# Attention: a new order of every engine's round, and the row of maxima sent by ScalarE from SBUF

### What is the reference?

```python
def _layernorm(x, axis=-1, eps=1e-05):
    m = jnp.mean(x, axis=axis, keepdims=True)
    v = jnp.var(x, axis=axis, keepdims=True)
    return (x - m) / jnp.sqrt(v + eps)
...
    def _L0_attn_ref(x, W_qkv, b_qkv, W_o, b_o):
        ...
        qkv = x @ W_qkv.T + b_qkv
        qkv = qkv.reshape(b, t, 3, N_HEADS, D_HEAD)
        Q, K, V = jnp.moveaxis(qkv, 2, 0)
        Q = Q.transpose(0, 2, 1, 3)
        K = K.transpose(0, 2, 1, 3)
        V = V.transpose(0, 2, 1, 3)
        scores = jnp.einsum('bhqd,bhkd->bhqk', Q, K) / np.sqrt(D_HEAD)
        causal = jnp.triu(jnp.full((t, t), -jnp.inf, dtype=scores.dtype), k=1)
        attn = jax.nn.softmax(scores + causal, axis=-1)
        O = jnp.einsum('bhqk,bhkd->bhqd', attn, V)
        O = O.transpose(0, 2, 1, 3).reshape(b, t, d)
        return O @ W_o.T + b_o
...
    x = x + _L0_attn_ref(_layernorm(x, axis=-1), L0_attn_W_qkv, L0_attn_b_qkv, L0_attn_W_o, L0_attn_b_o)
    x = x + _L0_ffn_ref(_layernorm(x, axis=-1), L0_ffn_w_router, ...)
    x = x + _L1_attn_ref(_layernorm(x, axis=-1), L1_attn_in_w, ...)
    x = x + _L1_ffn_ref(_layernorm(x, axis=-1), L1_ffn_gate_w, ...)
```

### What was edited?

The row of maxima goes from shiftT in SBUF straight into Qs, in one transfer that ScalarE issues; the DRAM buffer shift_rows and its semaphores are gone. Half 1 is sent behind exponential 1 and the copy of the last outputs, half 0 behind exponential 11, near the end of ScalarE's round. The first side job of TensorE's round after the values is now the transposition of half 1. The projection of queries and keys stands behind the last shifted scores, between weighings 1 and 2, which both move to the end. On SyncE the table store now stands ahead of the store of xT. VectorE's norm for the router (norm2) has one tile ahead of reduction 0 and one behind it, and the first stage's norm stands behind reductions 6 and 8. On GpSimd all four steps of the split come behind the last cut, with the output bias last. Each small job is now a function of its own, with the same instructions as before. Functions not shown below are such moves.

```diff
@@ -87,7 +87,6 @@
     k_parts = [nc.dram_tensor(f"k_parts{i}", [NPIECE, P, T], BF16).ap() for i in range(NBUF)]
@@ -112,7 +111,6 @@
     stack_in = [sem(ctx, f"stack_in{i}") for i in range(NBUF)]
@@ -162,8 +160,8 @@
             eng.wait_ge(s, value)
 
 
-    SIDE = [("v", B), ("shift1", C), ("x2T", R), ("oT", E), ("logits", R), ("onT", E), ("x1T", A),
-            ("shift0", B), ("qk", A), ("proj", E)]
+    SIDE = [("v", B), ("shift1", C), ("x2T", R), ("oT", E), ("logits", R),
+            ("onT", E), ("shift0", B), ("proj", E), ("x1T", A), ("qk", A)]
...
@@ -203,20 +201,6 @@
 
 
     def sync_program(sp):
-        def send_shift(j, c, lag, half):
-
-            b, p, n = seq(j, c, lag)
-            heads = slice(half * HALF, (half + 1) * HALF)
-            side_data(sp, j, c, f"shift{half}")
-            sp.dma_start(shift_rows[p][heads, :].rearrange("h (t k) -> (h t) k", t=TPB), shiftT[:, half, :]
-                         ).then_inc(shift_out[half], 16)
-            wait_alone(sp, shift_out[half], 16 * b + 16)
-            sp.dma_start(Qs[p][SHIFT_ROW:SHIFT_ROW + 1, heads, :].rearrange("p h t -> p (h t)"),
-                         shift_rows[p][heads, :].rearrange("(o h) t -> o (h t)", o=1)
-                         ).then_inc(shift_in[half][p], 16)
-
-
-
         wait_alone(sp, env.consts, env.CONSTS)
         for i in range(NBUF):
             for which, stack in enumerate((Ks[i], Qs[i])):
@@ -225,8 +209,6 @@
                              ).then_inc(masks_in, 16)
 
         def iteration(j, c):
-            if on(j, c, C):
-                send_shift(j, c, C, 1)
             if on(j, c, L):
@@ -247,15 +229,13 @@
                              w.zeros_bf[:, :]).then_inc(stack_in[p], 16)
             if on(j, c, R):
                 b, p, n = seq(j, c, R)
-                side_data(sp, j, c, "x2T")
-                sp.dma_start(xT[:, bass.ds(b * T, T)], xn2T[:, :]).then_inc(xT_out, 16)
-            if on(j, c, B):
-                send_shift(j, c, B, 0)
-            if on(j, c, R):
-                b, p, n = seq(j, c, R)
                 wait_alone(sp, score_done, b + 1)
                 sp.dma_start(env.table0[bass.ds(b * T, T), :].rearrange("(t p) d -> p t d", p=P),
                              xn2[:, :, :]).then_inc(table_out, 16)
+            if on(j, c, R):
+                b, p, n = seq(j, c, R)
+                side_data(sp, j, c, "x2T")
+                sp.dma_start(xT[:, bass.ds(b * T, T)], xn2T[:, :]).then_inc(xT_out, 16)
             if on(j, c, A):
                 b, p, n = seq(j, c, A)
@@ -347,81 +335,130 @@
                                             skip_group_check=True)
             last.then_inc(pv_done, 1)
 
...
         def iteration(j, c):
...
-                    shifted_scores(j, c, i)
-                if i in (5, 8, 11) and on(j, c, C):
-                    weigh(j, c, C, (i - 5) // 3)
+            project_values(j, c)
+            transpose_shift(j, c, C, 1)
+            scores(j, c, 0)
+            shifted_scores(j, c, 0)
+            scores(j, c, 1)
+            shifted_scores(j, c, 1)
+            weigh(j, c, E, 3)
+            scores(j, c, 2)
+            shifted_scores(j, c, 2)
+            scores(j, c, 3)
+            transpose_norm2(j, c)
+            transpose_outputs(j, c)
+            shifted_scores(j, c, 3)
+            scores(j, c, 4)
+            router(j, c)
+            shifted_scores(j, c, 4)
+            scores(j, c, 5)
+            shifted_scores(j, c, 5)
+            transpose_weighed(j, c)
+            scores(j, c, 6)
+            shifted_scores(j, c, 6)
+            scores(j, c, 7)
+            weigh(j, c, C, 0)
+            shifted_scores(j, c, 7)
+            scores(j, c, 8)
+            shifted_scores(j, c, 8)
+            transpose_shift(j, c, B, 0)
+            scores(j, c, 9)
+            shifted_scores(j, c, 9)
+            scores(j, c, 10)
+            project_outputs(j, c)
+            shifted_scores(j, c, 10)
+            transpose_norm1(j, c)
+            scores(j, c, 11)
+            shifted_scores(j, c, 11)
+            weigh(j, c, C, 1)
+            project_queries_keys(j, c)
+            weigh(j, c, C, 2)
@@ -430,18 +467,35 @@
         env.weights_wait(act)
 
         def copy_shift(j, c, lag, half):
+            if not on(j, c, lag):
+                return
             b, p, n = seq(j, c, lag)
             src, drained = side_full(act, j, c, f"shift{half}")
             if on(j, c, lag - 1):
-                act.wait_ge(shift_out[half], 16 * b)
+                _, pp, pn = seq(j, c, lag - 1)
+                wait_alone(act, shift_in[half][pp], 16 * pn + 16)
             nc.scalar.activation(shiftT[:, half, :], src[0:H, 0:P], ACT.Copy).then_inc(drained, 1)
 
+        def send_shift(j, c, lag, half):
+            if not on(j, c, lag):
+                return
+
+            b, p, n = seq(j, c, lag)
+            side_data(act, j, c, f"shift{half}")
+            heads = slice(half * HALF, (half + 1) * HALF)
+            act.dma_start(Qs[p][SHIFT_ROW:SHIFT_ROW + 1, heads, :].rearrange("p h t -> p (h t)"),
+                          shiftT[:, half, :]).then_inc(shift_in[half][p], 16)
+
...
         def iteration(j, c):
...
+            copy_shift(j, c, C, 1)
+            exponentials(j, c, 0)
+            exponentials(j, c, 1)
+            copy_outputs(j, c, E, 1)
+            send_shift(j, c, C, 1)
+            exponentials(j, c, 2)
+            copy_norm2(j, c)
+            exponentials(j, c, 3)
+            exponentials(j, c, 4)
+            exponentials(j, c, 5)
+            copy_weighed(j, c)
+            exponentials(j, c, 6)
+            exponentials(j, c, 7)
+            copy_shift(j, c, B, 0)
+            exponentials(j, c, 8)
+            score_decay(j, c)
+            exponentials(j, c, 9)
+            exponentials(j, c, 10)
+            copy_norm1(j, c)
+            exponentials(j, c, 11)
+            send_shift(j, c, B, 0)
+            copy_outputs(j, c, C, 0)
+            copy_queries_keys(j, c)
...
     def vector_program(dve):
...
         def iteration(j, c):
...
+            stats1(j, c)
+            norm2(j, c, 0)
+            reduce_scores(j, c, 0)
+            norm2(j, c, 1)
+            add_value_bias(j, c)
+            reduce_scores(j, c, 1)
+            reduce_scores(j, c, 2)
+            mean1(j, c)
+            invert_sums(j, c)
+            weighed(j, c)
+            reduce_scores(j, c, 3)
+            reduce_scores(j, c, 4)
+            reduce_scores(j, c, 5)
+            keep_logits(j, c)
+            reduce_scores(j, c, 6)
+            norm1(j, c, 0)
+            reduce_scores(j, c, 7)
+            reduce_scores(j, c, 8)
+            norm1(j, c, 1)
+            one_and_decay(j, c)
+            add_residual(j, c)
+            stats2(j, c)
+            score(j, c)
+            mean2(j, c)
+            reduce_scores(j, c, 9)
+            reduce_scores(j, c, 10)
+            reduce_scores(j, c, 11)
...
@@ -606,17 +765,27 @@
-        def cut(j, c, g):
-
+        def cut(j, c, g, part):
+            if not on(j, c, C):
+                return
             b, p, n = seq(j, c, C)
-            first = probs[g][:, 0:GH * T].rearrange("p (h q) -> p h q", h=GH)[:, :, 0:P]
-            second = probs[g][:, GH * T:].rearrange("p (h q) -> p h q", h=GH)
-            for part, tile in enumerate((first, second)):
-                wait_alone(pool, exp_done, UNITS * b + 3 * g + 2 + part)
-                nc.gpsimd.affine_select(out=tile, in_=tile, compare_op=ALU.is_ge, fill=0.0, base=0,
-                                        pattern=[[0, GH], [1, P]], channel_multiplier=-1).then_inc(cut_done, 1)
+            tile = probs[g][:, GH * T * part:GH * T + GH * P * part].rearrange("p (h q) -> p h q", h=GH)[:, :, 0:P]
+            wait_alone(pool, exp_done, UNITS * b + 3 * g + 2 + part)
+            nc.gpsimd.affine_select(out=tile, in_=tile, compare_op=ALU.is_ge, fill=0.0, base=0,
+                                    pattern=[[0, GH], [1, P]], channel_multiplier=-1).then_inc(cut_done, 1)
+
...
+        def add_output_bias(j, c):
+            if not on(j, c, A):
+                return
+            b, p, n = seq(j, c, A)
+            wait_alone(pool, ln1_out, 2 * b + 2)
+            rows = X[:, bass.ds(2 * b, TPB), :]
+            nc.gpsimd.tensor_tensor(rows, rows, w.bo[:, :].rearrange("p (t d) -> p t d", t=TPB), ALU.add
+                                    ).then_inc(bo_added, 1)
 
...
@@ -636,31 +805,21 @@
             ins.then_inc(split_step, 1)
 
         def iteration(j, c):
...
+            cut(j, c, 0, 0)
+            cut(j, c, 0, 1)
+            inverse_deviation(j, c, A, 0, ln1_stat, ln1_var, ln1_rstd)
+            cut(j, c, 1, 0)
+            cut(j, c, 1, 1)
+            cut(j, c, 2, 0)
+            cut(j, c, 2, 1)
+            cut(j, c, 3, 0)
+            cut(j, c, 3, 1)
+            inverse_deviation(j, c, E, 1, ln2_stat, ln2_var, ln2_rstd)
+            split(j, c, 0)
+            split(j, c, 1)
+            split(j, c, 2)
```

(195 more changed lines are left out.)

202 lines of the change are left out of this document (59 added, 143 removed).

### What does the profiler show before the change?

One profiled execution on the slowest core, in us unless ns is written; L12 is line 12 of the kernel. 1 busy time (PEld: TensorE's weight loads), 2 busy tenths in 40 slices (PEclk: granted clock), 3 DMA queues, 4 the chain that ended last, 5 costly groups with the idle time before them and its releaser, 6 DMA issues. The chain is left out here.

```text
span 1495.9 us, 33447 instructions
## 1 busy us (share of the span) xinstructions
PE 1184.5 (79%) x9397; PEld 892.3 (60%) x9399; DVE 962.4 (64%) x2795; ACT 598.9 (40%) x1399; POOL 731.7 (49%) x947
## 2 busy tenths in 40 slices
PE   1688888888888888699899967888885268999871
PEld 1466666666666665366566635766665167888640
DVE  3576677767677775766466635788866595677533
ACT  0255555555555555111244412444452104555310
POOL 4465666666566664001255347654321005555376
PEclk9999899999899999899999968999998558999995
DMA  9544455454555442600133311021000002335325
GB/s 200 125 116 108 114 121 121 108 124 109 117 121 116 110 122 56 241 24 11 28 84 79 69 41 29 22 51 29 15 16 15 29 0 55 79 75 74 61 53 154
DMA packets 120801, 120.55 MB, mean 81 GB/s; under 512 B 21088, under 2 KB 108608, under 8 KB 115744
## 3 DMA queue, kind: packets, MB, share of 16 engines
q1 hardware_dynamic: 111200, 99.84, 26.4%
q0 software_dynamic: 9536, 19.90, 7.3%
HBM read 72.63 MB, written 41.03 MB: 76 GB/s over the span
## 5 line engine op out<-in xcount | busy, mean ns | idle before, releaser
L587 DVE TENSOR_REDUCE neg_max<-s 128x2 f32<-128x512 f32 (+1 forms) x384 | 251.9, 682 | 108.4 <-PE s L303 108.0
L450 ACT ACTIVATE probs<-st 128x512 f32<-128x512 f32 x384 | 221.3, 593 | 186.6 <-PE st L324 178.2
L616 POOL TENSOR_SCALAR_AFFINE_SELECT probs<-probs 128x512 f32<-128x512 f32 x256 | 161.1, 638 | 179.5 <-ACT probs L450 179.1
L1074 POOL DMA_INDIRECT e_xs<-table,e_at x170 | 161.3, 949 | 130.8 <-DVE e_h L1186 58.4
L324 PE MATMUL st<-Qs,Ks 73*128 73x256 bf16 (+1 forms) x1024 | 157.6, 259 | 46.8 <-DMA Qs<-shift_rows 45.6
L303 PE MATMUL s<-Ks,Qs 128*128 128x128 bf16 (+1 forms) x1536 | 162.6, 232 | 39.6 <-DMA Qs<-zeros_bf 38.5
L1132 PE MATMUL e_gb<-e_gu,e_xsT 128*128 x522 | 178.5, 453 | 0.5 <-DVE e_h L1186 0.4
L303 PEld LDWEIGHTS s<-Ks,Qs 128*128 128x128 bf16 (+1 forms) x1536 | 123.6, 105 | 65.1 <-DMA Qs<-zeros_bf 26.2
L1169 ACT ACTIVATE e_gate<-e_gb,e_xs 128x128 f32<-128x128 f32 (+1 forms) x261 | 94.5, 398 | 111.5 <-PE e_gb L1132 111.3
L1180 DVE COPY e_hT<-e_hb 128x256 f32<-128x256 f32 x170 | 72.1, 424 | 82.7 <-PE e_hb L1141 82.7
L345 PE MATMUL o<-probs,V 128*32 128x256 f32 (+1 forms) x2048 | 115.6, 346 | 0.9 <-POOL probs L616 0.9
(11 more groups left out here) (212 smaller groups left out, 2368.0 us busy)
## 6 DMA issues: line engine op xcount, KB each, us to landing
Ks<-k_parts SPq DMA_DIRECT2D x96, 192.0 KB
Qs<-q_parts SPq DMA_DIRECT2D x96, 192.0 KB
e_sorted_y<-e_ys SPq DMA_DIRECT2D x41, 256.0 KB, 2.2
k_parts<-parts SPq DMA_DIRECT2D x32, 192.0 KB, 2.1
q_parts<-parts SPq DMA_DIRECT2D x32, 192.0 KB, 2.4
table<-xn SPq DMA_DIRECT2D x32, 132.0 KB, 2.2
table<-xn SPq DMA_DIRECT2D x8, 528.0 KB, 4.0
q_parts<-parts SPq DMA_DIRECT2D x32, 128.0 KB, 2.3
```

Of the source, the lines that this page charges most:

```text
L450: nc.scalar.activation(probs[g][:, part * 512:(part + 1) * 512], st_bank[i % ST_BANKS][:, :], ACT.Exp, scale=scale).then_inc(exp_done, 1)
L587: nc.vector.tensor_reduce(by_tile[:, t, h1:h1 + nh], s_bank[i % S_BANKS][:, 0:nh * (t + 1) * P].rearrange("p (h k) -> p h k", h=nh), AX.X, ...
L616: nc.gpsimd.affine_select(out=tile, in_=tile, compare_op=ALU.is_ge, fill=0.0, base=0, pattern=[[0, GH], [1, P]], channel_multiplier=-1).th ...
L1074: nc.gpsimd.indirect_dma_start(out=xs[u][:, :], out_offset=None, in_=m.table, in_offset=bass.IndirectOffsetOnAxis(ap=at[c][:, u:u + 1], ax ...
```

### How fast was the old version?

| what | value |
| --- | --- |
| time, median of 3 (lowest to highest) | 1502.41 us (1500.92 to 1504.66) |
| profiled execution: time / span | 1497.64 us / 1495.9 us |
| share of the span: PE, PEld, DVE, ACT, POOL | 79%, 60%, 64%, 40%, 49% |
| a steady round: first exponential to the next round's | 300.19 us to 316.86 us |
| TensorE's granted clock, 250 to 400 us | 0.93 |
| loads of the stacks in a round | 6 of 192 KB and one of 8 KB, on SyncE's queue |

### What did the forecast say?

The stacks' chain over two rounds was taken as the bound: 30.8 / 2 = 15.4 us, with small new waits 15.6 us a round. That takes 1.1 us off some 32 rounds, 35 us: 1467 us, range 1444 to 1498.

### What happened to the run time?

Change in run time: -2.4%.

The changed kernel takes 1463.84 us (median of 4, 1461.1 to 1471.06) against 1501.99 us before (median of 4, 1500.92 to 1504.66): a ratio of 0.9757, 95% interval 0.9733 to 0.978. The profiled execution has a span of 1459.2 us, 36.7 us under the one of before. All of it comes from attention: the first matmul of the next layer starts at 569.67 us instead of 608.67 us. From the first to the last of the 32 small loads that end a stack (Qs<-zeros_bf) it was 39.4 to 562.7 us before and is 39.3 to 527.8 us now, 31 rounds each: a mean round of 16.88 us and of 15.76 us. All times are of executions in one and the same state, but for the run with the new order and the row through DRAM, where three of four executions (1560.37 to 1583.33 us, among them the profiled one) were in a slower one, with a granted clock of 0.85 to 0.86 against 0.89 over the whole span.

What follows compares the result with a forecast made beforehand.

Steps and rivals of the forecast that it cites:

- The step that the row's wait goes: In attention, TensorE's 1.3 us a round wait for the row goes, as one 2 to 3 us transfer lands in time.
- The step from that wait to the gain: With the row's wait gone, the stacks' chain bounds attention's round: 15.6 us, 1.1 us off some 32 rounds, 35 us.
- The chain of the stacks over two rounds: First scores to those two rounds on: 10.2 us TensorE, 6.6 until split, 14.0 transfers; a round of 15.4 us.
- The new waits that were allowed for: VectorE's router normalization needs a store queued behind the stacks; small waits take the round from 15.4 to 15.6 us.
- The strongest way to the other side: The late row meets the stack loads, takes 6 us; TensorE waits about 2.4 us a round, about 1530 us; slower 0.11.

### Why was the prediction right in its time, and where its reasoning was short?

**The time.** Forecast were 1467 us, from a round of 15.6 us; measured are 1463.84 us and a mean round of 15.76 us, against 1501.99 us and 16.88 us before.

**The main cause.** Two parts of the change together give the whole gain. The row of maxima now arrives before it is needed, and VectorE's norm of the first stage no longer stands ahead of the division of the outputs, where it tied that division to the end of GpSimd's round. The kernel before with these two parts alone took 1459.06 us (0.973 of before, interval 0.9696 to 0.9764), as much as the whole change (0.9757, 0.9733 to 0.978). With the direct row alone it took 1521.33 us, slower than before. And the changed kernel with the norm put ahead of the division again took 1590.64 us, so the move of the norm is needed in either order. That the direct row is needed beside it rests on TensorE's wait for the row before, 45.6 us in the whole run; the norm moved alone, with the row still going through DRAM, was not run. The other moves together add no gain that these runs resolve.

**The step that the row's wait goes: right, with luck in every other round.** The prediction put the wait for the row at 1.3 us a round before, and said that a single transfer of 2 to 3 us, sent 3.2 us ahead of the next first scores, would land in time. TensorE waits 1.0 us for it in the whole run after, where it was 45.6 us. In one kind of round it went as said: sent 3.1 us ahead (308.85 for 311.99), landed in 2.3 us. In the other kind the row of half 0 (the first eight heads) took 6.2 to 6.8 us. Sent at 322.34 it landed at 329.04, while TensorE had been ready for its first scores since 325.63 (328.99 less 3.36 of idle time). That costs nothing only because TensorE waits for the stacks until 328.99 anyway.

**The step from that wait to the gain: wrong.** The prediction took the stacks' chain alone as what is left once the row's wait is gone, and said that no other engine is near its limit, by their busy time. With the row sent straight and the old order kept, the wait did go, and the kernel took 1521.33 us, 1.27% more than before. TensorE then waited 1.9 us a round for the divided outputs, which stood behind the first stage's norm on VectorE, which waited for GpSimd's reciprocal deviation at the end of a serial round; and 0.9 us a round for the router's norm. GpSimd is busy 94.8 us in 150 before, which says nothing of that chain. The prediction looked at the router's norm alone. That the time came out right rests on a part of the change that it never priced, the move of the first stage's norm, and to that extent it was luck.

**The chain of the stacks over two rounds: right, and it is the bound.** The prediction had 10.2 us of TensorE work, 6.6 us until the split is done and 14.0 us of transfers, 30.8 us for two rounds. One such pair of rounds in the trace after has 11.2, 7.0 and 13.3 us (297.57 to 308.75, to 315.72, to 328.99), 31.4 us in all. The errors partly cancel: 1.0 us more on TensorE (part of which ran at the lower clock), 0.4 us more until the split is done, and 0.7 us less for the transfers. With a third of the stacks' rows not loaded after the first batches, and all else the same, the kernel took 1403.73 us and a round 13.88 us. The cut of the loads thus gives back 1.9 us a round.

**The rest of the gain went into that chain's wait.** TensorE was idle for 39.6 us ahead of its scores in the whole run before and is so for 70.4 us after, of which 69.3 us are for the stacks; each figure has in it one wait of 16 to 17 us ahead of the very first scores. In every other round it idles 2.8 to 3.9 us, and behind that its granted clock is at the 1.2 GHz level for some 3 us, which cost 1.48 us in the round that was compared (4.18 against 2.70 us for the same work). The Trainium skill's page "TensorE: Matmul & The Clock Gate", section "What's actually happening", says that the array's clock is gated to half of 2.4 GHz after idleness and released by activity. This trace agrees, with 0.50 behind the wait and 1.00 from 302 us on.

**The new waits that were allowed for.** The store that VectorE's norm for the router needs is indeed later: VectorE waits 22.8 us for it in 8 rounds, against 11.9 us in 8 before. It brings TensorE next to none: 0.5 us for that norm from 40 to 560 us. The prediction had added 0.2 us a round for such waits, 15.6 us where its chain gave 15.4; the chain itself came out at 15.7 us (31.4 / 2), so that addition stood in for a chain priced too short.

**The strongest way to the other side: half of it did happen.** It had the late row meet the loads of the stacks, take 6 us, and lengthen TensorE's wait to 2.4 us a round. The landing was so in every other round: of nine rows of half 0 from 250 to 400 us, five took 6.2 to 6.8 us and four 1.7 to 2.5 us, though ScalarE's queue holds none of the loads. The wait did not follow, since TensorE waited for the stacks themselves in just these rounds. The Trainium skill's page "DMA: Bandwidth & Descriptors", section "Queues, rings and completion order", says that a transfer engine takes turns between the queues that have work for it, packet by packet. Here taking turns did not make the row short: 6.7 us behind the loads, against 2.3 us in the round before. The queue as such brought no gain in the old order (1515.09 us on SyncE's, 1521.33 us on ScalarE's, overlapping intervals). In the new order, with the row's two transfers through DRAM put back on SyncE's queue, the kernel took 1520.75 us in its fastest execution and up to 1583.33 us; in the trace of the slowest, half 1 waited behind the store of the split parts. That run changes route, queue and place in the program at once, and does not tell which of them matters.

**What stays open.** The old order with the norm moved and the row still through DRAM is the missing case. Which of the other moves help or hurt was not tried one by one. The two parts alone have the shorter round of the two traces (15.52 against 15.76 us), with a clock of 0.98 against 0.93, but their intervals against the kernel before overlap.

### What carries over to other kernels?

When several engines run a software pipeline in program order, a wait on the busiest engine may hide another chain that is nearly as long. Before counting its removal as gain, follow each operand that the engine takes next back over the round's border, through in-order engines that are far from busy too. A short operation that waits for a slow helper belongs behind the ones that TensorE waits for: here two tiles of a norm, some 1 us of work, decided between 1521 and 1459 us. A bound that spans two rounds shows as a long wait in every other round. And a median over transfers can hide two kinds of them: the row's median landing from 250 to 400 us is 1.7 us, with single ones of 6.8 us among them.

### What was not expected of the hardware?

- Taking a wait of about 1.45 us a round away, by sending the row straight on ScalarE's queue with the old order kept, made the kernel 1.3% slower. TensorE's idle time in the window 250 to 400 us was hardly more (150 less 126.1, against 150 less 127.1 us), but the granted clock was 0.87 instead of 0.93.
- The total of TensorE's waits does not give its granted clock, and neither does the length of a single one. From 250 to 400 us, with the idle time of the window: one wait of mostly 1.0 to 2.3 us for the stacks and one of 0.8 us in a round, clock 0.98 (20.5 us idle; old order, direct row, norm moved); 2.8 to 3.5 us in every other round, 0.93 (17.1 us; changed kernel); two waits in each round, of 1.2 and 1.5 us, 0.88 (25.1 us; old order, direct row on SyncE's queue); 4.0 to 4.2 us in each round, 0.79 (28.6 us; changed kernel with the norm ahead of the division). In the last, the round was 4.16 us longer than in the changed kernel, although the stacks' waits had gone.
- A transfer of 4 KB from 16 partitions of SBUF into one lands in 1.6 to 2.5 us in most cases in the changed kernel, and in 6.2 to 6.8 us when the loads of the stacks (six of 192 KB) were issued just ahead on the other queue. In the old order, sent some 3 us after the last of the same loads, it took 4.0 to 5.0 us on ScalarE's queue and 4.2 to 5.6 us on SyncE's: its own queue brought little. With the norm moved as well it took 3.9 to 7.3 us in every round, without a wait of TensorE in the list, as it is sent earlier in the round there.
